# Layer 3 of a graph network: a slot's own scores by one product of 36 columns, summed in halves of 8 slots

**Profile.** How to read it: one execution, slowest core, us unless ns; L and a number is a source line. 1 busy time by engine, 2 the same in 40 slices (tenths; PEclk the granted TensorE clock), 3 DMA queues, 4 the chain that set the end, 5 groups by cost and what they waited for, 6 DMA issues and landing times. The chain is left out here.

```text
span 4604.9 us, 74020 instructions
## 1 busy us (share of the span) xinstructions
PE 3271.1 (71%) x14810; PEld 2321.7 (50%) x14898; DVE 3259.3 (71%) x11036; ACT 2262.7 (49%) x8991; POOL 2863.4 (62%) x2739
## 2 busy tenths in 40 slices
PE   2787886877817777745777774677773668888886
PEld 1566664655615555533555543445442356666664
DVE  9877775866636666665777775778776378877786
ACT  0555554666513334344666663333343446655565
POOL 0577776777757777705777751777771076666632
PEclk9855555577656666666667776666665778888889
DMA  1000000000034444414555542444442386666642
GB/s 50 2 2 2 2 2 13 13 12 13 12 86 127 127 128 131 123 21 137 148 140 141 139 104 68 128 126 128 129 127 21 112 235 196 198 195 195 194 112 65
DMA packets 237503, 449.18 MB, mean 98 GB/s; under 512 B 82142, under 2 KB 134012, under 8 KB 236732
## 3 DMA queue, kind: packets, MB, share of 16 engines
q0 software_dynamic: 130816, 317.16, 26.5%
q1 hardware_dynamic: 106374, 128.47, 8.8%
HBM read 415.61 MB, written 29.80 MB: 97 GB/s over the span
## 5 line engine op out<-in xcount | busy, mean ns | idle before, releaser
L1555 POOL DMA_INDIRECT rows.4<-feats,by_dst_other.1 x464 | 510.2, 1100 | 457.3 <-issue 236.3
L1555 POOL DMA_INDIRECT rows.2<-feats,by_dst_other.1 x464 | 492.4, 1061 | 272.9 <-issue 137.5
L1555 POOL DMA_INDIRECT rows.3<-feats,by_src_other.1 x448 | 479.5, 1070 | 256.7 <-issue 131.0
L1555 POOL DMA_INDIRECT rows.1<-feats,by_dst_other.1 x464 | 499.2, 1076 | 177.9 <-issue 134.7
L964 POOL DMA_INDIRECT by_dst_records<-r_rec.1,r_idx.1 x448 | 443.5, 990 | 161.0 <-issue 127.4
L964 POOL DMA_INDIRECT by_src_records<-r_rec.2,r_idx.2 x416 | 412.4, 991 | 143.6 <-issue 104.2
L1775 ACT ACTIVATE rows.4<-rows.4,xres.1 128x65 f32<-128x65 f32 x1856 | 448.0, 335 | 0.9
L1686 PE MATMUL m_p.4<-rows.4,xres.1 128*128 128x264 f32 x1044 | 338.6, 455 | 101.7 <-DVE rows.4 L1924 67.1
L1667 PE MATMUL m_p.3<-rows.3,m_oh.3 128*128 128x260 f32 x896 | 386.9, 581 | 25.0 <-DVE rows.3 L1924 24.6
L1775 ACT ACTIVATE rows.2<-rows.2,e_prob.2 128x33 f32<-128x33 f32 x1856 | 397.9, 314 | 0.0
L1686 PE MATMUL m_p.1<-rows.1,m_oh.1 128*128 128x260 f32 x522 | 272.3, 627 | 30.4 <-issue 16.5
(11 more groups left out here) (748 smaller groups left out, 8608.3 us busy)
## 6 DMA issues: line engine op xcount, KB each, us to landing
e_line.1<-by_dst_own_row SPq DMA_DIRECT2D x29, 512.0 KB, 4.2
e_line.2<-by_dst_own_row SPq DMA_DIRECT2D x29, 512.0 KB, 4.3
e_line.4<-by_dst_own_row SPq DMA_DIRECT2D x58, 256.0 KB, 4.7
e_line.3<-by_src_own_row SPq DMA_DIRECT2D x28, 512.0 KB, 4.1
xres.1<-by_dst_masks SPq DMA_DIRECT2D x232, 48.0 KB
e_mask.2<-by_dst_masks SPq DMA_DIRECT2D x29, 320.0 KB
rows.1<-feats,by_dst_other.1 POOLq DMA_INDIRECT x464
rows.2<-feats,by_dst_other.1 POOLq DMA_INDIRECT x464
```

Source lines behind the costliest of these rows:

```text
L1555: pool.indirect_dma_start(out=rows[:, s % RING, :], out_offset=None, in_=feats, in_offset=bass.IndirectOffsetOnAxis(ap=g.other[:, s:s + 1] ...
```

**Old kernel.**

| | before |
|---|---|
| median of 3 runs | 4607.7 us (4603.85 to 4608.23) |
| span of the profiled execution (its own time is not given apart from it) | 4604.9 us |
| mean granted TensorE clock, as a share of full speed | 0.695 |
| row sums of layer 3 (source lines 1686 to 1942) | 3720 to 4500 us of the span |
| in these 780 us: TensorE, VectorE, ScalarE, GpSimd busy | 662, 620, 469, 474 us |
| granted clock there | 0.88 |

**Reference program.**

```python
def _gat_conv(x, src, dst, W, a_src, a_dst, bias, heads, out_ch, n_nodes):
    h = (x @ W).reshape(n_nodes, heads, out_ch)
    alpha_s = jnp.einsum('nhc,hc->nh', h, a_src)
    alpha_d = jnp.einsum('nhc,hc->nh', h, a_dst)
    e = jax.nn.leaky_relu(alpha_s[src] + alpha_d[dst], negative_slope=0.2)
    m = jax.ops.segment_max(e, dst, num_segments=n_nodes)
    ex = jnp.exp(e - m[dst])
    denom = jax.ops.segment_sum(ex, dst, num_segments=n_nodes)
    a = ex / (denom[dst] + 1e-16)
    msg = h[src] * a[:, :, None]
    out = jax.ops.segment_sum(msg, dst, num_segments=n_nodes)
    return out.reshape(n_nodes, heads * out_ch) + bias
...
out1 = _gat_conv(x_norm, src, dst, W1, a_src1, a_dst1, b1, H1, C1, n)
out2 = _gat_conv(x_norm, src, dst, W2, a_src2, a_dst2, b2, H2, C2, n)
x_cat = jax.nn.elu(jnp.concatenate([out1, out2], axis=-1))
return residual + x_cat @ Wu + bu
```

**Patch.** In layer 3 (two attentions, NC == 2) a slot's own scores are picked by one product of all three parts, 36 columns, in place of the two products. A slot then takes 64 columns of PSUM, and the bank holds 8 slots instead of 16. VectorE therefore sums the parts half a chunk at a time: the first half in a step of its own (`own_half(c + 2, 0)`, after the second group of slots of chunk c), the second where the whole chunk was summed before. TensorE waits before each half for VectorE to have summed the half before it. The other layers already had one product and one sum, and keep them.

```diff
-    STEP = 512 // CS
+    STEP = 512 // (HALF if NC == 2 else CS)
-    PARTS = 3 if NC == 1 else 2
+    HALVES = NC == 2
+    PER_BANK = HALF if HALVES else CS
...
-        po = ps("e_po", [P, CS, STEP], F32, c2)
+        po = ps("e_po", [P, PER_BANK, STEP], F32, c2)
...
-                    if c >= 1:
+                    if c >= 1 and not HALVES:
                         pe.wait_ge(S["own_summed"].sem, S["own_summed"].at(c))
...
                     if i == 0:
                         pe.wait_ge(S["own_hot"].sem, S["own_hot"].at(hh + 1))
+                        if HALVES and hh >= 1:
+                            pe.wait_ge(S["own_summed"].sem, S["own_summed"].at(hh))
...
-                    ins = pe.matmul(po[:, s - s0, 0:PARTS * HS], own_hot,
-                                    parts[:, 0:PARTS, bass.ds(ids[s % 4], 1), :].rearrange("p k a h -> p k (a h)"), start=True, stop=PARTS == 3)
-                    if PARTS == 2:
-                        ins = pe.matmul(po[:, s - s0, HS:2 * HS], own_hot,
-                                        parts[:, 2, bass.ds(ids[s % 4], 1), :].rearrange("p a h -> p (a h)"), start=False, stop=True)
+                    ins = pe.matmul(po[:, (s - s0) % PER_BANK, 0:3 * HS], own_hot,
+                                    parts[:, :, bass.ds(ids[s % 4], 1), :].rearrange("p k a h -> p k (a h)"), start=True, stop=True)
...
+            def own_half(c, j):
+
+                dve.wait_ge(S["own_picked"].sem, S["own_picked"].at(2 * c + j + 1))
+                if c >= 1:
+                    dve.wait_ge(S["turned"].sem, S["turned"].at(c))
+                dve.tensor_reduce(ev[:, j * HALF:(j + 1) * HALF, :], po[:, :, 0:3 * HS].rearrange("p s (k h) -> p s h k", k=3),
+                                  X, ALU.add).then_inc(S["own_summed"].sem, 1)
+
             def score(c):
...
-                dve.wait_ge(S["own_picked"].sem, S["own_picked"].at(halves(c)[-1] + 1))
-                dve.tensor_reduce(e, po[:, 0:m, 0:PARTS * HS].rearrange("p s (k h) -> p s h k", k=PARTS), X, ALU.add).then_inc(S["own_summed"].sem, 1)
-                dve.wait_ge(S["own_summed"].sem, S["own_summed"].at(c + 1))
+                if HALVES:
+                    own_half(c, 1)
+                    dve.wait_ge(S["own_summed"].sem, S["own_summed"].at(2 * c + 2))
+                else:
...
             onehots(0)
+            if HALVES:
+                own_half(0, 0)
             score(0)
             if NCH > 1 and CS == 16:
                 onehots(1)
+                if HALVES:
+                    own_half(1, 0)
...
+                    if HALVES and i == 1 and c + 2 < NCH:
+                        own_half(c + 2, 0)
                     chain(c + 1, i)
```

More of the change, by code:

```diff
@@ L81, in four_tiles @@
     v = eng.value_load(g.tiles4[0:1, bass.ds(word, 1)], min_val=0, max_val=T ** 4 - 1)
-    return [eng.snap(v % T), eng.snap((v // T) % T), eng.snap((v // T ** 2) % T), eng.snap(v // T ** 3)]
+    return [eng.snap(v % T), eng.snap((v // T) % T), eng.snap((v // T ** 2) % T),
+            eng.snap(v // T ** 3)]
 def base_tiles(eng, g, word, T, first, last):
@@ L1829, in score @@
                 e = ev[:, 0:m, :]
-                dve.wait_ge(S["own_picked"].sem, S["own_picked"].at(halves(c)[-1] + 1))
-                dve.tensor_reduce(e, po[:, 0:m, 0:PARTS * HS].rearrange("p s (k h) -> p s h k", k=PARTS), X, ALU.add).then_inc(S["own_summed"].sem, 1)
-                dve.wait_ge(S["own_summed"].sem, S["own_summed"].at(c + 1))
+                if HALVES:
+                    own_half(c, 1)
+                    dve.wait_ge(S["own_summed"].sem, S["own_summed"].at(2 * c + 2))
+                else:
+                    dve.wait_ge(S["own_picked"].sem, S["own_picked"].at(c + 1))
+                    dve.tensor_reduce(e, po[:, 0:m, 0:3 * HS].rearrange("p s (k h) -> p s h k", k=3), X, ALU.add).then_inc(S["own_summed"].sem, 1)
+                    dve.wait_ge(S["own_summed"].sem, S["own_summed"].at(c + 1))
                 last = (s0 + m) // 4
@@ L2001, in stream_edges @@
                       closed=SLOTS // 2 + NCH if PAIRS else 0, added=(SLOTS // 2 + NCH if PAIRS else SLOTS) + (NCH - 1) * NC, row_gate=NG - RB)
-        for name in ("own_summed", "scored", "turned", "topped", "ends_out", "carried", "carry_out", "carry_read", "rescale", "shifted", "exps",
+        counts["own_summed"] = SLOTS // HALF if HALVES else NCH
+        for name in ("scored", "turned", "topped", "ends_out", "carried", "carry_out", "carry_read", "rescale", "shifted", "exps",
                      "exps_back", "probs"):
```

**Outcome.** Faster: a run takes 0.84% less time than it did.

The kernel after takes 4561.23 us (median of 5 runs, 4556.49 to 4586.52) beside 4606.81 us before (4603.85 to 4608.23): the ratio is 0.9916, interval 0.9901 to 0.9931, so 0.84% faster. The forecast was 4565 us.

What follows compares the result with a forecast made beforehand. The prediction took TensorE's order to bound layer 3's chunks: about 1.0 us from the first pick and 0.5 to 1.0 us from the second, taken as 1.5 us over 29 chunks, about 43 us, giving 4565 us (8 in 10: 4540 to 4592).

Steps and rivals of the forecast that it cites:

- TensorE's order bounds the chunk: Layer 3's chunks: VectorE waits 114.9 us at its addition for TensorE to close a group's sums, some 4 us a chunk.
- A pick is bound by issue, 0.13 us for each of 8 products, 1.0 us a pick: Both picks of a chunk: dropping each slot's second product saves 0.13 us for 8 slots, 2.0 us at most a chunk.
- The second pick gives 0.5 to 1.0 us by issue: Second pick of a chunk: gives back only 0.5 to 1.0 us, since maxima and exponentials then come close to the path.
- Whether the clock changes is not in the sum: Behind the second pick: four products took 2.01 us at a lower clock; any change there was given no size.
- VectorE's price, 0.3 us a chunk: VectorE's sums: two of 288 elements at about 0.43 us each replace one of 551 ns, 0.3 us more a chunk.
- VectorE is then the one awaited: Behind the first pick: it gives back about 1.0 us, after which VectorE is the engine waited for.
- the forecast's 1.5 us a chunk: Both picks together save 1.5 us a chunk in layer 3, about 43 us over 29 chunks.
- The slower rival: VectorE's first half sum delays carries and shift by 0.5 us more than TensorE gains each chunk: about 4622 us; slower 0.06.

**Why the prediction was right.**

The main cause of the measured 45 us is the second product of each slot: with the two products put back, and everything else of the change kept, the kernel took 4611.8 us, 1.0001 times the kernel before (0.9991 to 1.0010). With that product left out of the kernel before, and no halves, it took 0.9875 of its time. The forecast of 4565 us had this cause. Its sum, though, came out partly by luck: some 0.7 of the 1.7 us saved in a chunk came from the products and the waits that it counted, and about 1.0 us from TensorE's clock, which it had put at nothing (estimates, worked out below).

A chunk is 16 slots in four groups of four. The own scores of a later chunk are picked in two picks of 8 slots, behind the row sums of the second and of the third group; the exponentials of the next chunk are transposed amid those of the fourth.

**TensorE's order bounds the chunk: right.** The forecast rested on VectorE's waits for TensorE behind the two picks. VectorE's wait at its addition, 114.9 us before, is 37.8 us after, and the row sums of layer 3 took 734.4 us instead of 779.2 us. The wait is no measure of the gain, however: with the two products put back it was 80.7 us, and the kernel was no faster than before.

**A pick is bound by issue, 0.13 us for each of 8 products, 1.0 us a pick: right for the first pick.** From the second group's rows to the rows behind the first pick TensorE took 8.21 us before and 7.12 us after, 1.09 us less in each of the chunks, some 31 us in 28. With two products put back in the first half alone it took 8.19 us again. This stretch hardly depends on the clock: in three chunks of the kernel before the rows ahead of the pick took 4.19 to 4.23 us at the upper level and the pick 3.90 to 4.13 us, in the others 5.76 us and 2.35 to 2.59 us, and the sum stayed between 8.11 and 8.35 us. The products queue up behind slow rows and then go in a burst. In such a burst they start 25 ns apart, as in the kernel before:

```profile
4113.18 0.17 PE L1618 MATMUL e_po.4<-e_parts.4,e_hot.4 128*128 x1
...
4113.20 0.17 PE L1621 MATMUL e_po.4<-e_parts.4,e_hot.4 128*128 x1
...
4113.23 0.17 PE L1618 MATMUL e_po.4<-e_parts.4,e_hot.4 128*128 x1
```

The number of products counts and not their width: with one product of 24 columns a slot the stretch took 7.10 us, with one of 36 columns 7.12 us. The Trainium skill (TensorE: Matmul & The Clock Gate, "Wait — 56ns, not 53.3ns?") says that starts never come closer than about 25 ns however narrow the product is; these rows agree.

**The second pick gives 0.5 to 1.0 us by issue: mis-sized.** From the first pick to the transposition of the exponentials a chunk took 0.88 us less, which looks right in size. But where no row behind the first pick ran at the lower clock level, this stretch took 8.90 us in the kernel after and 9.08 us with the two products put back in the second half alone: only some 0.2 us by issue. The runs also show that the gain is no sum of two picks. With the second product taken from the second half alone the kernel stood at 1.0000 of before; taken from the first half alone, at 0.9976; from both, at 0.9916. Two things lie in between:

- With two products in the first half alone, the rows behind the long first pick ran at half clock in all of 26 chunks. VectorE's additions and the exponentials waited for them, the shorter second pick was hidden in that wait, and the stretch took 9.96 us. (In the kernel before these rows were slow in 10 of 26 chunks, and those behind the second pick in the other 16.) When constant products filled the gaps of that first pick, TensorE had more to do, its rows ran at full clock, the stretch fell to 9.02 us, and the kernel went from 1.0000 to 0.9984 of before.
- With two products in the second half alone, the rows behind the second pick ran at half clock in 18 of 26 chunks, and the stretch took 10.58 us there; in the mean it was 10.28 us instead of 8.99 us.

**"Whether the clock changes is not in the sum": the term that was left out.** The forecast saw four products at 2.01 us behind the second pick and put nothing down for them. In the chunk of the kernel after that was set beside it the same four take 1.13 us. The mean granted clock of layer 3 rose from 0.88 to 0.93, and row products at the lower of the two levels fell from 14.3 to 7.7 of 64 a chunk. Neither number is the gain: with two products in both halves they were 0.92 and 7.9, at the time of the kernel before, since there all slow rows stood right behind the first pick, on the path. In the kernel after most stood ahead of it, where they cost nothing.

What the clock is worth can be estimated from the kernel before with its first pick filled, which kept all its products. Its nine chunks without slow rows behind the first pick took 25.94 us; the kernel before, with such rows in every chunk, took 27.34 us, so they cost 1.4 us a chunk. In the kernel after 14 chunks without such rows took 25.20 us and all 26 in the mean 25.61 us, so there they cost 0.4 us. That leaves 0.74 us a chunk for the products and the waits, and 1.0 us for the clock. The split rests on single executions and on chunks picked by their clock; the filled kernel as a whole came to 0.9991 of before (0.9981 to 1.0001), so filling that pick is no way to have this 1.0 us. The Trainium skill (TensorE: Matmul & The Clock Gate, "What's actually happening") says that the gate follows how busy the array has been; the filled pick agrees, with 1.13 us for four rows behind it against 1.35 to 1.97 us behind the thin one.

**VectorE's price, 0.3 us a chunk: right in size.** Two sums of 288 elements take 449 ns each against one of 551 ns, 0.35 us more. (The forecast's 0.43 us by proportion should read 0.41 us, which still gives 0.3 us.) In the chunks without slow rows behind the first pick the stretch over the second pick took 8.37 us in the filled kernel before and 8.48 us with the third part left out, both with one sum, and 8.90 us in the kernel after. These 0.4 to 0.5 us fit the half sum, which stands ahead of the carries there; no run tried it alone. That VectorE is then the one awaited is shown in part: TensorE waits 13.0 us for the exponentials, in 16 of 28 chunks, where it waited 5.1 us in 10. Beside the full set of products the two sums cost nothing (1.0001 of before). The kernel without halves and third part is faster than the kernel after, by 8 us in the medians and some 19 us by the ratios; the two were not taken apart.

So the forecast's 1.5 us a chunk and the measured 1.73 us (44.8 us in layer 3) are made of different terms. The first pick gave 1.09 us as forecast; the second gave by issue (0.2 us) less than the kernel lost in the same stretch beside those with one sum (0.4 to 0.5 us); and the clock, which was not in the sum, gave the rest. The slower rival, that the half sum would push the carries back, did not come as a loss: in the chunks set side by side the waits at the two additions fell from 1.45 and 2.40 us to 0.56 and 0.48 us.

**What to carry to other kernels.**

Count narrow products with register addresses by their number: one of 36 columns cost what one of 24 did, and a second one lengthened a pick by 0.13 us wherever TensorE had run its queue dry. Whether the longer pick costs time depends on who waits behind it: 1.09 us of the first pick showed in full, of the second only some 0.2 us. Look at what follows a thin stretch of TensorE as well, since rows at half clock behind it can cost as much as the stretch itself. The mean granted clock doesn't tell: at 0.92 to 0.93 one kernel gained 45 us and others nothing. And don't add up savings of two places in one chain: here either place alone gave 0 and 0.24%, both together 0.84%.

**What the runs showed of the hardware that was not expected.**

- Work that nobody needs made a kernel faster: with 12 more TensorE instructions in each chunk, placed in the gaps of a thin pick, it went from 1.0000 to 0.9984 of the kernel before (intervals 0.9990 to 1.0009 and 0.9973 to 0.9995, which overlap a little).
- The clock fell with TensorE never idle for long: ahead of the slow rows in the kernel with two products in the first half stood about 4 us of products of 0.18 us each, with idle gaps of 0.65 and 0.59 us.
- The low stretch moves rather than goes. In the kernel after, counted from the second group's rows, 11 of 26 chunks have no slow row and take 25.07 to 25.11 us, often every other one; 11 have slow rows in the fourth group and take 25.88 to 26.30 us. Its five runs lie further apart (4556.5 to 4586.5 us) than the five of the kernel before (4603.9 to 4608.2 us; in two later sets of 23 and 19 runs the kernel before spread over 11 and 18 us). The two longest of the five had the lower mean granted clock, 0.692 and 0.694 against 0.699 to 0.700. That this made the difference is not shown.
